# Decoder layer on one core: key differences and context normalising on GpSimd, one maximum over two PSUM banks, and a new order of turns round the batch boundary

**Profile.** One profiled execution on the slowest core, in us unless ns is written; L12 is line 12 of the kernel. 1 busy time (PEld: TensorE's weight loads), 2 busy tenths in 40 slices (PEclk: granted clock), 3 DMA queues, 4 the chain that ended last, 5 costly groups with the idle time before them and its releaser, 6 DMA issues. The chain is left out here.

```text
span 2777.4 us, 47042 instructions
## 1 busy us (share of the span) xinstructions
PE 2513.7 (91%) x15794; PEld 1563.5 (56%) x15794; DVE 1832.2 (66%) x3045; ACT 1093.0 (39%) x1733; POOL 1798.4 (65%) x759
## 2 busy tenths in 40 slices
PE   6999868888796999999999999999999999999398
PEld 4545456666563555555555555555555555555288
DVE  6888757777755666666666666666666666664376
ACT  3223223333340444444444444444444444444043
POOL 1444528687780678677677677777777777768221
PEclk9999879899896999999999999999999999999699
DMA  4000044555464333332342342242242242230111
GB/s 122 19 18 24 12 121 116 145 156 161 117 178 101 74 72 65 69 78 59 69 84 59 65 88 59 59 93 59 59 92 60 59 88 59 65 74 16 32 42 42
DMA packets 310371, 210.37 MB, mean 76 GB/s; under 512 B 200054, under 2 KB 289354, under 8 KB 310176
## 3 DMA queue, kind: packets, MB, share of 16 engines
q1 hardware_dynamic: 310304, 209.51, 31.6%
HBM read 149.98 MB, written 59.48 MB: 75 GB/s over the span
## 5 line engine op out<-in xcount | busy, mean ns | idle before, releaser
L1592 POOL TENSOR_TENSOR x_acc<-x_acc,x_prob 120x1600 f32<-120x1600 f32 (+1 forms) x320 | 1157.7, 3618 | 90.1 <-ACT x_prob L1610 67.6
L1705 DVE TENSOR_REDUCE x_mx<-x_ring 115x1 f32<-115x480 f32 (+3 forms) x1344 | 830.8, 654 | 430.5 <-PE x_ring L1845 410.8
L1610 ACT ACTIVATE x_prob<-x_scores 120x800 f32<-120x800 f32 (+1 forms) x768 | 601.8, 835 | 591.2 <-PE x_scores L1777 581.6
L1797 PE MATMUL x_context<-x_prob,x_kv 120*64 120x400 f32 (+1 forms) x3072 | 600.6, 512 | 0.0
L1845 PE MATMUL x_ring<-x_kh,x_qm 64*115 64x480 f32 (+3 forms) x1344 | 448.2, 448 | 17.6 <-ACT x_dens L1632 12.4
L1845 PEld LDWEIGHTS x_ring<-x_kh,x_qm 64*115 64x115 f32 (+1 forms) x1344 | 189.0, 174 | 332.0 <-issue 175.6
L1592 POOL TENSOR_TENSOR x_acc<-x_prob 121x1600 f32<-121x1600 f32 x32 | 115.3, 3603 | 371.4 <-ACT x_prob L1610 371.4
L1797 PEld LDWEIGHTS x_context<-x_prob,x_kv 120*64 120x64 f32 (+1 forms) x3072 | 186.2, 136 | 237.2 <-issue 186.9
L1777 PE MATMUL x_scores<-x_qh,x_dh 64*120 64x400 f32 (+1 forms) x1536 | 299.1, 359 | 0.3 <-ACT x_prob L1610 0.3
L1777 PE MATMUL x_scores<-x_ql,x_dh 64*120 64x400 f32 (+1 forms) x1536 | 283.2, 341 | 0.0
L1777 PE MATMUL x_scores<-x_qh,x_dl 64*120 64x400 f32 (+1 forms) x1536 | 283.0, 341 | 0.0
(11 more groups left out here) (172 smaller groups left out, 3279.5 us busy)
## 6 DMA issues: line engine op xcount, KB each, us to landing
x_kr<-scratch_kr SPq DMA_DIRECT2D x64, 363.0 KB
x_kd<-scratch_kd SPq DMA_DIRECT2D x64, 332.8 KB
x_rden<-scratch_rden SPq DMA_DIRECT2D x68, 200.0 KB, 3.5
scratch_qh<-q_qsh SPq DMA_DIRECT2D x64, 200.0 KB, 4.3
scratch_ql<-q_qsl SPq DMA_DIRECT2D x64, 200.0 KB, 4.4
x_qm<-scratch_qh SPq DMA_DIRECT2D x64, 200.0 KB, 3.3
x_qh<-scratch_qh SPq DMA_DIRECT2D x64, 200.0 KB, 4.7
x_ql<-scratch_ql SPq DMA_DIRECT2D x64, 200.0 KB, 5.3
```

The lines of the kernel that those rows point to most:

```text
L1592: pool.tensor_tensor(acc[0:rows, parity], first, prob[0:rows, c % PR], ALU.add).then_inc(acc_done.sem, 1)
L1610: act.activation(prob[0:rows, c % PR, u * HALF:(u + 1) * HALF].rearrange("p (j s) -> p j s", j=2), psc[0:rows, u, :, 0:BANK], ACT.Exp).the ...
L1705: dve.tensor_reduce(mx[0:block_rows(r), t * MB + r, i:i + 1], ring[0:block_rows(r), bank, 0:b - a], AX.X, ALU.max).then_inc(rg.read[bank], 1)
L1797: mm = pe.matmul(pav[DC * s:DC * s + DC, j, 0:BANK], kv[0:rows, parity, c], prob[0:rows, c % PR, cols], start=c == 0, stop=c == LC - 1)
```

**Starting point.**

| what | us |
|---|---|
| time, median of 3 runs (2779.1 to 2781.63) | 2781.01 |
| time of the profiled execution | 2779.19 |
| its span | 2777.4 |
| busy: PE, DVE, ACT, POOL | 2513.7, 1832.2, 1093.0, 1798.4 |
| query stage: 600 to 700 us, busy PE, DVE, ACT, POOL of 100 us (granted clock 0.92) | 91.97, 71.18, 40.37, 77.67 |
| cross attention: 1200 to 1400 us, the same, of 200 us (granted clock 1.00) | 195.09, 132.72, 90.59, 151.39 |
| GpSimd, mean of one: middle product; key products; key sum (384 elements each) | 1.174; 1.019, 1.015; 1.003 |
| cross attention, 1200 to 2200 us: GpSimd sum of exponentials; VectorE maximum of one bank | 3.618; 0.654 |
| query stage: turns of normalised rows between 600 and 760 us, 8 matmuls each: starts of the first and last matmul of three groups | 600.3, 710.5 |

**Computes.**

```python
B, S = 32, 100;  H, K, D_C, D_CQ, R = 16, 128, 64, 192, 64;  L = 1444
q_hk  = (hidden_q @ Wq.T).reshape(B, S, H, K)
q_big = einsum('bshk,hkq->bshq', q_hk, w_kc_q)
q_big = q_big * cos_q + rotate_half(q_big) * sin_q
kv_r  = kv_c * cos_k + rotate_half(kv_c) * sin_k
q_r   = einsum('bshq,hqr->bhsr', q_big, W_qr)
k_r   = einsum('bld,hdr->bhlr', kv_r, W_kr)
attn  = softmax(einsum('bhsr,bhlr->bhsl', q_r, k_r))
ctx_c = einsum('bhsl,bld->bhsd', attn, kv_r)
return einsum('bhsd,hkd->bhsk', ctx_c, w_kc_kv).reshape(B, S, H * K) @ Wo.T
```

**Patch.** In the query stage the key differences go from VectorE to GpSimd, in two halves, right behind the rotation of each batch's keys. The middle chunk of the even pairs of heads is multiplied by VectorE from PSUM (four products of 64 partitions); ScalarE's copies and GpSimd's products stay for the odd pairs. In the cross attention the two score blocks of a maximum fill both banks, one VectorE instruction reduces both, and it frees them together. GpSimd normalises the context, after the sum of step 9; VectorE did it at the end of the batch. The turns of keys and differences are spread over steps 0, 1, 2 and 11; both denominators are made behind step 4; three maxima stand round the scores of step 0, one in each of steps 1, 2, 3 and 5, two in the others. The query block that the maxima use is double-buffered, and the loads are put in another order.

```diff
+            def key_steps(k, i):                                   # GpSimd
+                pool.wait_ge(k_rotated.sem, k_rotated.at(k, 2 * i + 2))
+                wait(pool, k_stored[(i + 1) % 2].sem, k_stored[(i + 1) % 2].at(k, 32 * ((i + 1) // 2)))
+                for part in (slice(0, LC // 2), slice(LC // 2, LC - 1)):
+                    step = pool.tensor_tensor(kdiff[:, part], krot[:, i % 2, 1 + part.start:1 + part.stop],
+                                              krot[:, i % 2, part], ALU.subtract)
+                step.then_inc(k_diffed.sem, 1)
             def slot(k, parity, more):
                 for p in range(HP):
-                    rotate_middle(k, p)
-                    if p == 1 and more:
+                    if p == 2 and more:
                         rows_rstd(k + 1)
                     if p % 2 == 0:
                         rope_products(k, p // 2)
                     else:
+                        rotate_middle(k, p)
                         rope_sum(k, p // 2)
+                        key_steps(k, p // 2)
...
-                    copy_middle(k, p)                              # ScalarE
+                    if p % 2 == 1:
+                        copy_middle(k, p)
...
+            def rotate(k, p):                                      # VectorE
+                full, top, bottom = slice(0, P), slice(0, DC), slice(DC, P)
+                steps = [(0, ((full, cosq, full, 0), (full, sinq, full, 1))),
+                         (1, ((top, cosq, top, 2), (top, sinq, bottom, 2), (bottom, cosq, top, 5), (bottom, sinq, bottom, 5))),
+                         (2, ((full, cosq, full, 3), (full, sinq, full, 4)))]
+                dve.wait_ge(p_filled.sem, p_filled.at(k, p - 3))
+                for c, ops in steps:
+                    if c == 1 and p % 2 == 1:
+                        continue
...
-                dve.tensor_tensor(kdiff[:], krot[:, i % 2, 1:LC], krot[:, i % 2, 0:LC - 1],
-                                  ALU.subtract).then_inc(k_diffed.sem, 1)
...
-        order = [[("kT", 2), ("dT", 0), ("out",), ("dT", 1), ("dT", 2), ("context",), *next(pairs),
-                  ("scores", 0), ("scores", 1)]]
-        for c in range(1, LC):
-            last = c == LC - 1
-            order.append([*([] if last else next(pairs)), ("scores", 0), ("scores", 1),
-                          *([("mT",), ("kT", 0), ("kT", 1)] if last else next(pairs)), ("context",),
-                          *([("den", c - 4)] if c in (4, 5) else [])])
+        order = []
+        for c in range(LC):
+            if c == 0:
+                own = [("out",), ("dT", 0), ("context",), *largest(1), ("scores", 0), *largest(1), ("scores", 1), *largest(1)]
+            else:
+                own = [*largest(0 if c in (1, 2, 3, 5) else 1), ("scores", 0), ("scores", 1), *largest(1), ("context",)]
+            own += {1: [("dT", 2)], 2: [("dT", 1), ("kT", 2)], 4: [("den", 0), ("den", 1)],
+                    LC - 1: [("mT",), ("kT", 0), ("kT", 1)]}.get(c, [])
+            order.append(own)
...
-            def maximum(n, t, r, i):
-                bank, value = rg.place(n, ("max", t, r, i))
-                dve.wait_ge(rg.filled[bank], value)
+            def maximum(n, r, i):
+                u = ("max", r, i)
+                wait_filled(dve, n, u)
                 a, b = span[i]
-                dve.tensor_reduce(mx[0:block_rows(r), t * MB + r, i:i + 1], ring[0:block_rows(r), bank, 0:b - a], AX.X,
-                                  ALU.max).then_inc(rg.read[bank], 1)
+                dve.tensor_reduce(best[0:block_rows(r), :, r, i], ring[0:block_rows(r), :, 0:b - a], AX.X,
+                                  ALU.max).then_inc(read_sem(u), 1)
...
+            def normalise(n):                                      # GpSimd
+                wait(pool, ctx_saved.sem, ctx_saved.at(n, 0))
+                pool.wait_ge(rden_loaded.sem, rden_loaded.at(n, 32))
+                wait_filled(pool, n, ("out",))
+                for j in range(2):
+                    pool.tensor_tensor(ctxn[:, j], ctxs[:, j], rden[:, j], ALU.mult).then_inc(ctx_normed.sem, 1)
...
                     pool.tensor_tensor(acc[0:rows, parity], first, prob[0:rows, c % PR],
                                        ALU.add).then_inc(acc_done.sem, 1)
+                    if c == 9:
+                        normalise(n)
...
             def make(n, parity, u):
-                bank, value = rg.place(n, u)
-                wait(pe, rg.read[bank], value - 1)
+                for sem, value in rg.earlier(n, u):
+                    wait(pe, sem, value)
...
-                    mm = pe.matmul(ring[0:block_rows(r), bank, 0:b - a], qm[part, r * MR:r * MR + block_rows(r)],
-                                   kh[part, a:b], start=True, stop=True)
+                    for t in range(2):
+                        part = slice(DC * t, DC * t + DC)
+                        mm = pe.matmul(ring[0:block_rows(r), t, 0:b - a],
+                                       qm[part, 1 - parity, r * MR:r * MR + block_rows(r)], kh[part, a:b],
+                                       start=True, stop=True)
```

More of the change, by code:

```diff
@@ L914, in phase_queries, with rotations @@
         block = ctx.enter_context(nc.Block())
+        def rotations(p):
+            return p // 2 * 5 + p % 2 * 3
         @block.sync
@@ L1292, in __init__ @@
     def __init__(self, ctx, nc, name, units, first, last_units, last):
[L1293 to L1298, removed]
-        self.filled = [ctx.enter_context(nc.semaphore(f"{name}_filled{i}")) for i in range(2)]
@@ L1300, in __init__ @@
-        self.read = [ctx.enter_context(nc.semaphore(f"{name}_read{i}")) for i in range(2)]
-    def place(self, n, unit):
-        if isinstance(n, int) and n >= self.last:
[L1305 to L1308, removed]
+        self.units, self.last, self.where, self.last_where = units, last, {}, {}
+        self.filled = [ctx.enter_context(nc.semaphore(f"{name}_filled{i}")) for i in range(2)]
@@ new lines, in __init__, with reader @@
+        self.read = [ctx.enter_context(nc.semaphore(f"{name}_read{i}")) for i in range(3)]
+        self.banks, single = {}, 0
+        for u in units:
+            self.banks[u] = (0, 1) if u[0] == "max" else (single % 2,)
+            single += u[0] != "max"
+        self.each = self.count(units, self.where)
+        self.first = self.count(first, {})
+        self.count([u for n, u in last_units], self.last_where, last_units)
+    def reader(self, u):
+        return 2 if u[0] == "max" else self.banks[u][0]
@@ new lines, in count, with credit, value @@
+    def count(self, units, where, keys=None):
+        totals = {("filled", i): 0 for i in range(2)} | {("read", i): 0 for i in range(3)}
+        for n, u in enumerate(units):
+            for b in self.banks[u]:
+                totals["filled", b] += 1
+            totals["read", self.reader(u)] += 1
+            where[keys[n] if keys else u] = dict(totals)
+        return totals
+    def credit(self, what, i):
+        return self.each[what, i] - self.first[what, i]
+    def value(self, n, u, what, i):
+        each = self.each[what, i]
+        if isinstance(n, int) and n >= self.last:
+            return (self.last + 2) * each + self.last_where[n, u][what, i]
+        return n * each + (2 * each + self.where[u][what, i])
@@ new lines, in fill, with release, earlier @@
+    def fill(self, n, u):
+        return [(self.filled[b], self.value(n, u, "filled", b)) for b in self.banks[u]]
+    def release(self, n, u):
+        i = self.reader(u)
+        return self.read[i], self.value(n, u, "read", i)
+    def earlier(self, n, u):
+        found, seen = [], []
+        for b in self.banks[u]:
+            if isinstance(n, int) and n >= self.last:
+                keys = [(self.last - 1, v) for v in self.units] + list(self.last_where)
+                place = keys.index((n, u))
+                m, v = next(key for key in reversed(keys[:place]) if b in self.banks[key[1]])
+            else:
+                place = self.units.index(u)
+                before = [(0, v) for v in self.units[:place]]
+                back, v = next(key for key in reversed([(1, v) for v in self.units] + before) if b in self.banks[key[1]])
+                m = n - back
+            if v not in seen:
+                seen.append(v)
+                found.append(self.release(m, v))
+        return found
@@ L1366, in phase_cross_attention, with largest @@
         ring = ps("ring", [P, 2, 512])
-        pairs = iter([[("max", t, r, i) for t in range(2)] for r in range(MB) for i in range(3)])
-        order = [[("kT", 2), ("dT", 0), ("out",), ("dT", 1), ("dT", 2), ("context",), *next(pairs),
-                  ("scores", 0), ("scores", 1)]]
-        for c in range(1, LC):
-            last = c == LC - 1
-            order.append([*([] if last else next(pairs)), ("scores", 0), ("scores", 1),
-                          *([("mT",), ("kT", 0), ("kT", 1)] if last else next(pairs)), ("context",),
```

(88 more changed lines are left out.)

152 lines of the change are left out of this document (65 added, 87 removed).

**After the run.** Faster: a run takes 1.7% less time than it did.

The changed kernel takes 2734.4 us (median of 4 runs, 2732.11 to 2734.57) against 2781.32 us, a ratio of 0.9829 (95% interval 0.9812 to 0.9846): 47 us faster. The time lies in the range; of the 72 us forecast, 47 came.

A forecast was written before the change was run, and what follows sets the result against it. TensorE was taken as the bound: about 45 us of a query group once waits for normalised rows go, and 97% busy in cross attention. 2781 - 59 (query stage) - 13 (cross attention) = 2709 us, range 2682 to 2748.

The forecast's parts named there:

- TensorE's own 45 us a group: Query stage: chunks, head products and turns need about 45 us of TensorE per group of four batches; a group lasted 55.
- moving the difference off VectorE is what frees it: Query stage: VectorE's 12.92 us difference delays normalised rows; moving it to GpSimd ends TensorE's 7.4 us waits.
- the query term: Query stage: a group comes down from 55 to about 46.5 us; seven groups with a turn give back 59 us.
- the allowance of 1.5 us over TensorE's 45: Query stage: a group was put at about 46.5 us, against TensorE's own need of about 45 us.
- the cross attention, 13 us gained by the forecast: Cross attention: shorter reductions and dropped waits, less new waits, net 0.4 us a batch from 52.4 us, 13 us in all.
- The turnaround of a pair of blocks: Cross attention, first scores: a pair's turnaround was put at 1.65 us, with 1.05 us of work to cover it.
- the seven steps with two maxima: Cross attention: one reduction takes about 1.13 instead of 1.26 us, leaving a wait of about 0.25 us in each step.
- two places round the first scores: Cross attention: three maxima stand round the first scores, adding two new waits of 0.6 us each.
- The way to the other side that was named: Both banks empty per maximum and batch start cost 3 us a batch more (96 us); with GpSimd's part, 2835 us; slower 0.04.
- Its other half: Query stage: GpSimd, at 42 of 45 us, takes half of the gain (30 us), as part of the 2835 us case.

**Why the prediction was right on the total and wrong on one of its two parts.**

**The main cause: VectorE no longer stands still behind GpSimd in the query stage, which ends 72 us sooner; the cross attention gives 28 us of that back.** In the kernel before, VectorE's key difference, 0.88 us when alone, took 12.3 to 13.7 us once ahead of each of the seven turns (the transposes of the next group's normalised rows). The normalised rows came behind it, TensorE waited 7.4 us for them, and its granted clock was 0.50, its lower level, behind that. Afterwards a group of four batches takes 44.4 instead of 54.5 us, and the cross attention starts 72.4 us sooner. With the query stage changed alone the kernel took 2706.9 instead of 2779.4 us. What shows that the stand-still is the cause: with nothing but waits of GpSimd for its own instructions added to the kernel before, so that its stream has breaks of 0.1 to 0.2 us, the kernel took 2730.7 instead of 2779.7 us, and no difference took over 1.7 us. That is 49 of the 72 us. The other 23 come with the work that was moved (a group takes 47.2 us with the waits alone, 44.4 with the change); how they divide over its parts was not separated.

**Right: where the gain lies.** The prediction put it at the turns of the normalised rows, with TensorE's own 45 us a group as the next bound; TensorE is now busy for 100 of 100 us.

**Partly luck: that the total stayed in the range.** The query stage gave 13 us more than forecast and the cross attention came out 41 us worse; the two errors cancel in part, and the forecast was 25 us too low (28 by the spans of the traces, which differ by 44.7 us where the times differ by 47).

**Wrong in its reason: that moving the difference off VectorE is what frees it.** With the differences left out of the kernel before, it took 2760.0 instead of 2781.7 us only: a normalising of 0.4 us, also on SBUF, stood still for 10.4 to 11.7 us instead. With the differences back on VectorE and the middle chunks split, the kernel took 2741.8 us, 7 us more than the change. So the other half of the query change is nearly enough by itself: GpSimd has half of its middle products, and idles for 1.2 to 3.5 us about every 12 us. With the differences on GpSimd and no split there is no stand-still either, but GpSimd is busy for 99 of 100 us and sets the pace: 2766.0 us. The Trainium skill, "SBUF — State Buffer", section "SBUF: two separate sides", says that a VectorE instruction with two SBUF inputs contends with a GpSimd instruction that reads SBUF, and that the one that comes second is blocked for the whole instruction of the other. The traces agree on the pair of engines, and show a block longer than one instruction: in the kernel before one difference stood behind a dozen GpSimd instructions of 1.0 us.

**Too small: the query term, 59 us against 72.** Seven groups had been counted, at 8.4 us each. From the first turn of the rows to the last TensorE now needs 296.2 instead of 365.9 us, 69.7 us less: a group came down to 44.4 us, not 46.5, as the turn takes 0.9 us at full clock, where 1.5 us had been read at the lower one, and the allowance of 1.5 us over TensorE's 45 was not needed. From the last turn to the cross attention, a stretch that was not counted, pass 74.7 instead of 79.8 us, 5.1 us less; the first turn came 2.4 us later.

**Wrong in sign: the cross attention, 13 us gained by the forecast, 28 us lost by the trace.** From its first instruction to the end of the kernel pass 1961.6 instead of 1933.8 us. With only that stage changed the kernel took 2808.9 instead of 2779.4 us. Two things failed. The turnaround of a pair of blocks, from TensorE's start to the banks being free, had been put at 1.65 us; it is 1.83 us, as VectorE starts 0.61 us behind TensorE and reduces for 1.17 us. Where two pairs stand close, TensorE waits for the difference: 0.25 us had been set for each of the seven steps with two maxima, and 0.41 us is measured (such a step takes 3.72 us; a step with one pair that need not wait takes 3.00, and a second pair costs TensorE 0.31), no less than the 0.40 us of before, so nothing was saved there. 0.6 us had been set for each of two places round the first scores, and 0.7 and 0.8 us are measured (1.83 us from start to start, less the work between). A batch takes 53.0 instead of 52.5 us, where 52.0 was forecast. And the start of the stage was left out of the sum: in the first batch slot TensorE has almost only maxima, the two engines can't overlap when one instruction holds both banks, and a pair takes 2.11 instead of 1.50 us. From the stage's start to the second output pass 77.1 instead of 64.8 us, 12.3 us more; 21 longer pairs make 12.8 us.

What shows that it is the shared instruction and not the new order: with one instruction for each bank again, in the same new order, the kernel took 2668.0 us, 66 us less than the change, with 65.4 us from the stage's start to the second output and 51.3 us for a batch. A batch is then 1.2 us shorter than in the kernel before, and the stretch up to the second output only 0.6 us longer, so the rest of the change to this stage is a gain there, and the one instruction over two banks eats it. What it saves VectorE, 0.06 us a pair (1.17 against two of 0.61), is time of an engine that does not set the pace.

**The way to the other side that was named, both banks having to be empty, was the right one; its size was not.** It had been given 3 us a batch on top of the forecast; a batch came out 1.0 us above the forecast, and 1.7 us above the kernel with one instruction for each bank. Its other half, that GpSimd's load takes half of the query stage's gain, did not come: TensorE is busy for 100 of 100 us there.

**Open:** at which boundary between two GpSimd instructions VectorE gets in. In the kernel before and in the one without differences VectorE's instruction came 5 to 15 GpSimd instructions behind GpSimd's last break and got in at none of the 10 to 13 boundaries that followed, not even where it had come 0.05 us behind one. In the one with the differences on GpSimd it came 3 or 4 instructions behind a break and got in behind one instruction, at a boundary with no idle time. In the one with the added waits it often got in between two instructions whose rows touch, and with one instruction for each bank a normalising that came 6 instructions behind a break was through after 1.3 us. So the distance to the last break does not decide it alone, and no run tells what does.

**What to carry to other kernels.**

Look in the timeline for a VectorE instruction on SBUF that takes ten times its usual time, and lay GpSimd's rows beside it: if they touch, let GpSimd wait for its own last instruction after each pair (enough here, and worth 49 us) before moving work between the engines. A double buffer that is filled and read as one is a single buffer: fusing two instructions over both banks saves 0.06 us of the reader and costs the overlap of both engines, most of all where nothing else stands between. Sum up every stretch in which the changed work runs, the first slot of a pipeline too, since there its waits have no cover. And take the border between two stages from an instruction that the change leaves in its place: a marker inside the changed stage moves with the new order, here by 6.5 us.

**What the runs showed of the hardware.**

- A VectorE instruction on SBUF (a difference of two SBUF operands, or a normalising with one) waited 10.4 to 13.7 us behind GpSimd instructions of 1.0 us each that followed without a break, and came in when that run ended. With GpSimd waiting for its own instructions after each pair, which left breaks of 0.1 to 0.2 us, the difference took 0.88 to 1.69 us, also where it came in inside a pair. Products that read PSUM kept their 0.57 us beside the same stream.
- Once in, four normalising instructions passed one for each GpSimd instruction: 4.2 to 4.4 us instead of 1.37.
- One reduction of 2 x 480 elements from two PSUM banks took 1.16 us, two of 480 took 1.22 us.
